# The second expert's rows are added in memory by accumulating scatters, and the last stage reads one row per token

## The chip, the cores and the metric

One Trainium2 chip, one of its cores. The metric is the device time of the whole program in microseconds (us). The 8192 tokens (4 batches of 2048) have 256 channels each, all in 32-bit floats.

## The reference, cut to what matters

```python
h = _layernorm(x) * (1 + ca) + sa
x = x + ga * attention(h)                       # 4 batches, S = 2048, one head of 128
h = _layernorm(x) * (1 + cb) + sb
shared = (silu(h @ shared_gate.T) * (h @ shared_up.T)) @ shared_down.T
probs = sigmoid(h @ router_w.T + routing_bias)  # 8 experts
scores, indices = top_k(probs, 2); scores /= scores.sum(-1)
combined = sum over the token's 2 experts e of scores[e] * expert_e(h)   # silu(gate) * up, then down
x = x + gb * (shared + combined)
```

Each token thus gets two rows of 256 numbers, one from each of its two experts, and they are summed, multiplied by the gate `gb`, and added to what the shared expert and the residual give.

## The kernel before, in words

The program has two phases. The attention phase takes the first 627 us. In the second phase, `ffn_phase`, a tile is 128 tokens, and there are 64 tiles (`NT`). TensorE (PE) goes through three stages of it:

- 40 steps (`ALL`) of the shared expert. The first 32 (`STEPS`) also turn the rows for the router: VectorE (DVE) chooses two experts for each token and a place for its row in each expert's region of the DRAM tensor `x_rows`, and GpSimd (POOL) scatters each tile twice into it (L1170). Meanwhile SyncE's queue (SP) loads the residual rows (L1811), writes the padding rows from the tile `pad` (L1113), loads the first expert's weights (L1115), and then waits for `free_known` (L1117), which DVE gives after the last place is known. Then it writes eight more blocks of padding (L1120), for which POOL waits (L1173) ahead of the first expert block.
- 135 expert blocks (`NBLK`) of 128 gathered rows, up to one expert after another. For each block POOL loads the rows (`load`, L1180, two blocks ahead, once PE has turned the block before), PE turns them (L827), multiplies by gate and up (L845), turns the product (L835) and multiplies by down (L31 to L33), ScalarE (ACT) scales the result by the token's score into `y` (L1269), and POOL scatters the 128 rows of 1 KB to the DRAM tensor `y_rows` (L1186). Four words ride on each row of `x_rows`: the token's number, the place of its first copy, and two numbers for the score. DVE copies them (`rides`, L1590), and `tell` works out from them whether this is the token's first expert (`is_first`, L1598), which row the result goes to (`goes_to`, L1601) and the score (L1603). The first expert's row goes to row `token`, the second's to row `T + token`, so that `y_rows` has 2T rows and every one is written once; padding rows go to 128 spare rows behind them. In `scatter`, POOL waits for the landing of the previous block's scatter (`y_sent`) and for the scaled result (`y_copied`). SP loads the weights of the next experts in 12 pieces each (L1138).
- 24 further steps (`LATE`) of the shared expert. In them the output is put together in 32 chunks (`CHUNKS`) of two tiles, with eight slots (`SLOTS`). SP loads the first experts' rows of a chunk (L1143), POOL adds the second experts' rows with an accumulating load into the same slot (L1204), DVE multiplies by the gate (`gate_chunk`, L1610) and adds to the rest (`output_chunk`, L1616), and SP stores the chunk (L1153) and loads the one eight further on. The order of these among DVE's work for PE is written out by hand.

The two queues that the change touches are SP's and POOL's. Each engine takes its instructions in the order written.

Of the kernel before, what the change touches and what calls it, by code (L numbers as in the profile page):

```python
# [22 lines left out]
P = 128  # L23
# [921 lines left out]
def ffn_phase(nc, d, out):  # L945
# [20 lines left out]
    RING = d.ring  # L966
    C = 2
    CHUNKS = NT // C
    SLOTS = 8
    PIECE = I  # L970
    PIECES = 6 * W // PIECE
# [2 lines left out]
    with ExitStack() as ctx:  # L974
# [65 lines left out]
        y_sent = [sem("y_sent0"), sem("y_sent1")]  # L1040
        y_copied, ride_done, told = sem("y_copied"), sem("ride_done"), sem("told")
        y_in = [sem(f"y_in{i}") for i in range(SLOTS)]
        y_sum = [sem(f"y_sum{i}") for i in range(SLOTS)]
        gated_done, out_done, stored = sem("gated"), sem("out_done"), sem("stored")

        block = ctx.enter_context(nc.Block())
# [6 lines left out]
        CLOSE = GROUPS - 2  # L1053

        shared_weights = [columns_of(d.w_shared, 3 * W, W * k, n) for k, n in enumerate((I, I, H))]
        y_v = d.y_rows[0:2 * T, :].rearrange("(k t p) h -> k p t h", k=2, p=P)
        half = lambda j, par: j // 2 if isinstance(j, int) else (j - par) // 2

        def at(j):
# [39 lines left out]
        @block.sync  # L1099
        def _(sp):  # L1100
            sp.dma_start(rows[:, :, 0:H], d.mod_d.rearrange("o (b n) -> o b n", b=NB)[:, :, 3 * H:4 * H]
                         .to_broadcast([P, NB, H])).then_inc(gate_loaded, 16)
            for j in range(2):
                for k in range(HC):
                    src = d.mod_d.rearrange("o (b j c p) -> p (o j) c b", b=NB, j=4, c=HC)[:, j + 1, k, :]
                    sp.dma_start(d.mod_cols[:, j, k, :], src, allow_slow_non_contiguous=True).then_inc(gate_loaded, 16)
            for semaphore, value in d.x1_stored:
                sp.wait_ge(semaphore, value)
            for b in range(NB):
                if b not in d.first_half:  # L1110
                    d.load_rows(sp, b)
            sp.wait_ge(d.s_const, d.n_tables)
            sp.dma_start(d.x_rows[d.spare_row:d.spare_row + P * E, :].rearrange("(e p) h -> p e h", p=P),  # L1113
                         d.pad[:].unsqueeze(1).to_broadcast([P, E, ROW])).then_inc(padded, 16)
            sp.dma_start(d.w_all[:, 0, :].bitcast(F32), d.w_parts[1].rearrange("p a n -> p (a n)")  # L1115
                         ).then_inc(d.w_ready, 16)
            sp.wait_ge(free_known, 1)  # L1117
            for e in range(E):
                row = sp.value_load(free_i[0:1, e:e + 1], min_val=0, max_val=d.all_rows - P)
                sp.dma_start(d.x_rows[ds(row, P), :], d.pad[:]).then_inc(padded, 16)  # L1120
            for b in range(NB):
                sp.wait_ge(x_loaded[b], 16)
            sp.wait_ge(gate_loaded, 80)

            sp.wait_ge(plan, PLAN)
            sp.wait_ge(f.xT_mm, ALL)
            sp.wait_ge(gy_done, ALL)
            for i in range(2):
                sp.wait_ge(sent[i], ONCE * (GROUPS // RING))
            sp.wait_ge(d.w_ready, 16)  # L1130
            for e in range(1, E):
                if e >= 2:

                    end = sp.value_load(d.ends_i[0:1, e - 2:e - 1], min_val=0, max_val=NBLK)
                    hold(sp, d, f.y_mm, end + ALL)
                for k in range(PIECES):
                    part, o = k % 2, PIECE * (k // 2)
                    sp.dma_start(d.w_all[:, e % 2, 3 * W * part + o:3 * W * part + o + PIECE].bitcast(F32),  # L1138
                                 d.w_parts[e + 1, :, part, o:o + PIECE]).then_inc(d.w_ready, 16)
                    sp.wait_ge(d.w_ready, 16 * (PIECES * (e - 1) + k + 2))  # L1140

            def load(k):
                sp.dma_start(slots[:, k % SLOTS], y_v[0, :, C * k:C * k + C, :]).then_inc(y_in[k % SLOTS], 16)  # L1143

            sp.wait_ge(f.y_mm, L0)
            for par in range(2):
                sp.wait_ge(y_sent[par], 16 * ((NBLK + 1 - par) // 2))
            for k in range(SLOTS):
                load(k)
            for k in range(CHUNKS):  # L1150
                sp.wait_ge(out_done, k + 1)
                n = C * k
                sp.dma_start(out[n // TB, :, n % TB:n % TB + C, :], Z[:, d.home(n):d.home(n) + C, :]  # L1153
                             ).then_inc(stored, 16)
                if k + SLOTS < CHUNKS:
                    load(k + SLOTS)
            sp.wait_ge(stored, 16 * CHUNKS)

        @block.gpsimd
        def _(pool):  # L1160
            d.set_tables(pool)
            deviations(pool, d, NB - 1)
            for g, (first, size) in enumerate(d.groups):
                pool.wait_ge(rows_ready, first + size)
                pool.wait_ge(placed, 2 * g + 2)
                for i in range(size):
                    for part in range(2):
                        n = STEPS * part + first + i
                        for k in range(2):
                            pool.indirect_dma_start(  # L1170
                                d.x_rows, bass.IndirectOffsetOnAxis(ap=place_i[:, k, n:n + 1], axis=0),
                                h_rows[g % RING][:, part, i, :], None).then_inc(sent[g % RING], 16)
            pool.wait_ge(padded, 16 * (E + 1))  # L1173
            pool.wait_ge(plan, PLAN)
            for i in range(RING):
                pool.wait_ge(sent[i], ONCE * (GROUPS // RING))

            def load(j, par):
                row = pool.value_load(d.table[0:1, 0, at(j)], min_val=0, max_val=d.all_rows - P)
                pool.dma_start(h[:, par, :], d.x_rows[ds(row, P), :]).then_inc(h_in[par], 16)  # L1180

            def scatter(j, par):
                if inside(j - 1, NBLK):
                    hold(pool, d, y_sent[1 - par], 16 * half(j - 1, 1 - par) + 16)
                hold(pool, d, y_copied, j + 1)
                pool.indirect_dma_start(d.y_rows, bass.IndirectOffsetOnAxis(ap=goes_to[:, par, :], axis=0),  # L1186
                                        y[:, par, :], None).then_inc(y_sent[par], 16)

            def step(j, par):
                if inside(j + 2, NBLK):  # L1190
                    pool.wait_ge(ride_done, j + 1)
                    hold(pool, d, f.xT_mm, j + ALL + 1)
                    load(j + 2, par)
                if inside(j - 2, NBLK):
                    scatter(j - 2, par)

            load(0, 0)
            load(1, 1)
            steps(pool, step)
            scatter(NBLK - 2, NBLK % 2)  # L1200
            scatter(NBLK - 1, (NBLK - 1) % 2)
            for k in range(CHUNKS):
                pool.wait_ge(y_in[k % SLOTS], 16 * (k // SLOTS + 1))
                pool.dma_start(slots[:, k % SLOTS], y_v[1, :, C * k:C * k + C, :], accum_op=ALU.add  # L1204
                               ).then_inc(y_sum[k % SLOTS], 16)

        @block.scalar
        def _(act):
# [212 lines left out]
        def _(dve):  # L1421
# [170 lines left out]
            def tell(j, par):  # L1592
# [3 lines left out]
                if inside(j - 2, NBLK):  # L1596
# [1 line left out]
                dve.tensor_tensor(is_first[:, par:par + 1], ride[:, par, 1:2], d.block_rows[:, at(j)],  # L1598
                                  ALU.is_equal).then_inc(told, 1)
                dve.wait_ge(told, 3 * j + 1)  # L1600
                dve.scalar_tensor_tensor(out=goes_to[:, par, :], in0=is_first[:, par:par + 1], scalar=-float(T),  # L1601
                                         in1=ride[:, par, 0:1], op0=ALU.mult, op1=ALU.add).then_inc(told, 1)
                dve.scalar_tensor_tensor(out=score[:, par:par + 1], in0=is_first[:, par:par + 1],  # L1603
                                         scalar=ride[:, par, 3:4], in1=ride[:, par, 2:3],
                                         op0=ALU.mult, op1=ALU.add).then_inc(told, 1)

            def gate_chunk(k):
                dve.wait_ge(y_sum[k % SLOTS], 16 * (k // SLOTS + 1))
                gate = rows[:, C * k // TB, 0:H].unsqueeze(1).to_broadcast([P, C, H])
                dve.tensor_tensor(slots[:, k % SLOTS], slots[:, k % SLOTS], gate, ALU.mult).then_inc(gated_done, 1)  # L1610

# [88 lines left out]
def constants(nc, d, sb, sem, E, NBLK):  # L1700
# [29 lines left out]
    def set_tables(pool):  # L1730
# [3 lines left out]
            allow_small_or_imprecise_dtypes=True).then_inc(d.s_const, 1)  # L1734
        count(c.numbers[:], 1, NBLK, 0, 0)
        count(c.own_rows[:], P, NBLK, 0, 1)
        count(d.tokens[:], P, d.NT, P * d.NT, 1)
        pool.memset(d.pad[:, 0:H], 0.0).then_inc(d.s_const, 1)
        count(d.pad[:, H:H + 1], 1, 1, 2 * P * d.NT, 1)
        pool.memset(d.pad[:, H + 1:H + 2], -1.0).then_inc(d.s_const, 1)  # L1740
        pool.memset(d.pad[:, H + 2:H + 4], 0.0).then_inc(d.s_const, 1)
        pool.wait_ge(d.s_const, d.n_tables)
# [5 lines left out]
def layer(nc, x, mask, cT_in, wmod, wqkv, wo, shared_gate, shared_up, shared_down, router_w, router_bias,  # L1748
# [5 lines left out]
    TOP = 2  # L1754
# [16 lines left out]
    d.x1 = nc.dram_tensor("x1", (T, H), F32, kind="Internal").ap()  # L1771
    d.x_rows = nc.dram_tensor("x_rows", (d.all_rows, d.row), F32, kind="Internal").ap()
    d.mod_d = nc.dram_tensor("mod_d", (1, NB * 4 * H), F32, kind="Internal").ap()
    d.y_rows = nc.dram_tensor("y_rows", (TOP * T + P, H), F32, kind="Internal").ap()
    d.w_parts = nc.dram_tensor("w_parts", (E + 1, P, 2, 3 * d.piece), F32, kind="Internal").ap()
    one_row = lambda a: a.rearrange("p a b -> p (a b)")
    d.matrices = [one_row(a) for a in (shared_gate, shared_up, shared_down)]
# [90 lines left out]
```

## Time and profile before

| | |
|---|---|
| time, median of 3 runs | 1666.78 us (1666.2 to 1669.41) |
| time of the profiled execution | 1667.44 us |
| its span, first to last instruction | 1665.8 us |
| PE busy | 1635.1 us, 98% |
| DVE, ACT, POOL busy | 65%, 49%, 37% |
| granted clock of TensorE, mean | 0.996 |
| DMA | 189.83 MB moved |

The profiled execution took 1.6 us more than its span, for what lies around it. Idle time of an engine other than the one that sets the pace costs nothing by itself. A time "to landing" is that from the issue of a DMA to its completion. The DMA share is the mean busy share of the core's 16 DMA engines, and it can read a little above 1.

### The profile page before, as it was taken

The page shows a single profiled execution, that of the slowest core. Times are in us where ns is not written, and L with a number is a line of the kernel's source. Part 1 is how long each engine was busy: PE and PEld are TensorE (multiplying, and loading weights), DVE is VectorE, ACT ScalarE, POOL GpSimd, SP SyncE. Part 2 cuts the span into 40 slices and gives each one's busy share as a digit, 9 for nine tenths or more (in the row PEclk, how much of TensorE's full clock was granted, in tenths as well). Part 3 has the DMA queues.
Part 4 walks back from the last instruction along what each step waited for, and adds up shares of the span by engine and source line. Part 5 has one row for each costly group of instructions (what it writes and reads, how often), then busy time and mean ns, then how long its engine had stood idle before and what let it go on. Part 6 is the DMA issues. An engine that isn't in the chain of part 4 may idle for free.

```text
span 1665.8 us, 35834 instructions
## 1 busy us (share of the span) xinstructions
PE 1635.1 (98%) x10891; PEld 1471.0 (88%) x10892; DVE 1078.1 (65%) x2600; ACT 814.5 (49%) x1595; POOL 617.6 (37%) x685
## 2 busy tenths in 40 slices
PE   8999999999999999999989999999999999999998
PEld 7799999999999997888878888888888888888887
DVE  6777787778777876788774444444444444444688
ACT  5565665656655555555443333333333333334554
POOL 2544335433522101465662333333333333333331
PEclk9999999999999999999999999999999999999999
DMA  3233433344344516122233223133223432111896
GB/s 127 83 114 129 132 130 125 115 140 131 111 136 162 211 56 222 57 93 84 91 116 100 72 89 95 57 114 113 84 82 111 123 105 78 54 54 51 199 251 164
DMA packets 110770, 189.83 MB, mean 114 GB/s; under 512 B 15124, under 2 KB 75156, under 8 KB 110424
## 3 DMA queue, kind: packets, MB, share of 16 engines
q1 hardware_dynamic: 81480, 125.40, 23.2%
q0 software_dynamic: 27808, 61.12, 13.0%
q10 hardware_dynamic: 1392, 2.10, 0.3%
q8 instruction: 58, 0.95, 0.2%
q14 instruction: 32, 0.26, 0.1%
HBM read 106.60 MB, written 81.97 MB: 113 GB/s over the span
## 4 chain that ended last, share of the span: by engine, by line
PE 56%; DVE 5%; ACT 1%; issue 0%; DVEq 0%; ACTq 0%
PE f_bank L845 33%; PE f_bank L31 5%; PE f_bank L33 5%; PE f_bank L32 5%; PE f_bank L835 5%; PE f_bank L827 3%; DVE f_prod L888 1%; DVE f_aT_lo L882 0%; DVE f_xT_lo L877 0%; ACT w_all L1220 0%; ACT more_rows L1220 0%; DVE w_all L1454 0%; DVE Z L1460 0%; DVE w_all L1425 0%; DVE more_rows L1425 0%
## 5 line engine op out<-in xcount | busy, mean ns | idle before, releaser
L845 PE MATMUL f_bank<-w_all,f_xT_hi 128*128 x1080 | 350.6, 405 | 0.7 <-issue 0.4
L888 DVE TENSOR_TENSOR f_prod<-f_silu_g,f_bank 128x512 f32<-128x512 f32 x199 | 136.7, 687 | 206.1 <-PE f_bank L845 205.9
L882 DVE TENSOR_TENSOR f_aT_lo<-f_bank,f_aT_hi 128x512 fp32r<-128x512 f32 x199 | 137.1, 689 | 159.1 <-ACT f_aT_hi L869 159.1
L845 PEld LDWEIGHTS f_bank<-w_all,f_xT_hi 128*128 128x128 f32 x1080 | 193.0, 188 | 38.7 <-issue 2.0
L1269 ACT ACTIVATE more_rows<-f_bank,score 128x256 f32<-128x256 f32 x135 | 64.2, 475 | 328.0 <-PE f_bank L33 326.3
L1180 POOL DMA_DIRECT2D more_rows<-x_rows x135 | 74.8, 554 | 379.9 <-PE f_bank L827 366.5
L845 PE MATMUL f_bank<-w_all,f_xT_lo 128*128 x540 | 212.8, 394 | 0.0
L869 ACT ACTIVATE f_aT_hi<-f_bank 128x512 fp32r<-128x512 f32 x199 | 117.9, 593 | 137.9 <-PE f_bank L835 137.9
L845 PE MATMUL f_bank<-w_shared,f_xT_hi 128*128 128x512 f32 x512 | 181.8, 431 | 0.0
L690 DVE TENSOR_REDUCE bmax<-s_pair 128x1 f32<-128x512 f32 (+1 forms) x192 | 166.4, 867 | 14.0 <-PE s_pair L33 10.7
L403 ACT ACTIVATE pT_hi<-t_pair 128x512 fp32r<-128x512 f32 (+1 forms) x192 | 135.7, 747 | 78.1 <-PE t_pair L549 76.5
L873 ACT ACTIVATE f_silu_g<-f_bank 128x512 f32<-128x512 f32 x199 | 118.6, 596 | 111.4 <-PE f_bank L845 111.2
L709 DVE TENSOR_TENSOR pT_lo<-t_pair,pT_hi 128x512 fp32r<-128x512 f32 (+1 forms) x192 | 160.1, 862 | 16.1 <-ACT pT_hi L403 14.1
L396 ACT ACTIVATE prob<-s_pair,negmax 128x1024 f32<-128x1024 f32 x128 | 141.6, 1113 | 55.2 <-DVE negmax L702 55.2
L1186 POOL DMA_INDIRECT y_rows<-more_rows,goes_to x135 | 136.3, 1010 | 85.1 <-issue 64.5
L33 PE MATMUL f_bank<-w_all,f_aT_lo 128*128 x540 | 151.2, 280 | 0.0
L32 PE MATMUL f_bank<-w_all,f_aT_hi 128*128 x540 | 150.6, 279 | 0.0
L31 PE MATMUL f_bank<-w_all,f_aT_hi 128*128 x540 | 150.6, 279 | 0.0
L31 PE MATMUL o_bank<-pT_hi,v_hi 128*128 128x256 f32 x512 | 145.9, 285 | 0.0
L33 PE MATMUL o_bank<-pT_hi,v_lo 128*128 128x256 f32 x512 | 144.0, 281 | 0.0
L32 PE MATMUL o_bank<-pT_lo,v_hi 128*128 128x256 f32 x512 | 143.7, 281 | 0.0
L549 PE MATMUL t_pair<-ident,prob 128*128 128x128 f32 x1024 | 132.9, 273 | 2.2 <-ACT prob L396 2.2
(258 smaller groups left out, 4154.6 us busy)
## 6 DMA issues: line engine op xcount, KB each, us to landing
w_all<-w_parts SPq DMA_DIRECT2D x84, 256.0 KB, 2.7
more_rows<-x_rows POOLq DMA_DIRECT2D x135, 130.0 KB, 2.4
w_parts<-piece_hi SPq DMA_DIRECT2D x27, 512.0 KB, 2.6
w_parts<-piece_raw SPq DMA_DIRECT2D x27, 512.0 KB, 3.5
XS<-in_x SPq DMA_DIRECT2D x32, 256.0 KB, 2.9
XR<-in_x SPq DMA_DIRECT2D x32, 256.0 KB, 2.7
x<-XR SPq DMA_DIRECT2D x32, 256.0 KB, 4.4
Z<-x SPq DMA_DIRECT2D x4, 2048.0 KB, 11.1
```

The lines of the kernel that those rows point to most:

```text
L31: pe.matmul(out, l_hi, r_hi, start=first, stop=False)
L32: pe.matmul(out, l_hi, r_lo, start=False, stop=False)
L33: return pe.matmul(out, l_lo, r_hi, start=False, stop=last)
L396: act.activation(prob[:, c, PAIR * h:PAIR * h + PAIR], s_pair[h][:], ACT.Exp, bias=negmax[:, c:c + 1], accum_out=esum[:, G % 2, c, h:h + 1 ...
L403: act.activation(pT_hi[:, r:r + 4 * n, P * c:P * c + P], t_pair[:, 512 * i:512 * (i + n)].rearrange("p (k q) -> p k q", q=P), ACT.Copy).th ...
L549: mm = pe.transpose(t_pair[:, 512 * i + P * k:512 * i + P * k + P], prob[:, c, o:o + P], ident[:])
L690: dve.tensor_reduce(bmax[:, c, i:i + 1], ap, AX_X, ALU.max).then_inc(max_done, 1)
L709: dve.tensor_tensor(pT_lo[o], t_pair[:, 512 * i:512 * (i + n)].rearrange("p (k q) -> p k q", q=P), pT_hi[o].bitcast(F32), ALU.subtract).th ...
L845: mm = pe.matmul(out[:, 0:I], l, w, start=(c == 0 and k == 0), stop=(c == HC - 1 and k == 2))
L882: dve.tensor_tensor(flat(aT_lo, par), a_bank[:, 0:I], flat(aT_hi, par).bitcast(F32), ALU.subtract).then_inc(f.aT_lo_done, 1)
L888: dve.tensor_tensor(prod[:, par, :], silu_g[:, par, :], u_bank[:, 0:I], ALU.mult).then_inc(f.prod_done, 1)
L1186: pool.indirect_dma_start(d.y_rows, bass.IndirectOffsetOnAxis(ap=goes_to[:, par, :], axis=0), y[:, par, :], None).then_inc(y_sent[par], 16)
```

## The change

`y_rows` now has T rows (and the 128 spare ones). SP fills it with zeros ahead of the expert blocks: 16 DMAs (`ZEROS`) of 512 rows, each waited for before the next is issued, and one for the spare rows. They stand in SP's queue between the load of the first expert's weights and the wait for `free_known`. Every scatter of the expert blocks adds to the row that is there instead of writing it, and both experts of a token go to row `token`; POOL waits for the zeros ahead of the first block's steps. In the last stage the accumulating loads are gone from POOL's queue, and DVE waits for SP's load instead. The token numbers and the number of the spare rows, set by constants, change accordingly. `is_first` still chooses the score.

```diff
+    ZEROS = 16
-        y_sum = [sem(f"y_sum{i}") for i in range(SLOTS)]
+        zeroed = sem("zeroed")
-        y_v = d.y_rows[0:2 * T, :].rearrange("(k t p) h -> k p t h", k=2, p=P)
+        y_v = d.y_rows[0:T, :].rearrange("(t p) h -> p t h", p=P)
@@ SP, behind L1115
+            for k in range(ZEROS):
+                sp.dma_start(y_v[:, NT // ZEROS * k:NT // ZEROS * (k + 1), :],
+                             d.pad[:, 0:H].unsqueeze(1).to_broadcast([P, NT // ZEROS, H])).then_inc(zeroed, 16)
+                sp.wait_ge(zeroed, 16 * k + 16)
+            sp.dma_start(d.y_rows[T:T + P, :], d.pad[:, 0:H]).then_inc(zeroed, 16)
             sp.wait_ge(free_known, 1)
@@ SP, load(k) of the last stage
-                sp.dma_start(slots[:, k % SLOTS], y_v[0, :, C * k:C * k + C, :]).then_inc(y_in[k % SLOTS], 16)
+                sp.dma_start(slots[:, k % SLOTS], y_v[:, C * k:C * k + C, :]).then_inc(y_in[k % SLOTS], 16)
@@ POOL, scatter
                 pool.indirect_dma_start(d.y_rows, bass.IndirectOffsetOnAxis(ap=goes_to[:, par, :], axis=0),
-                                        y[:, par, :], None).then_inc(y_sent[par], 16)
+                                        y[:, par, :], None, compute_op=ALU.add).then_inc(y_sent[par], 16)
@@ POOL
             load(1, 1)
+            pool.wait_ge(zeroed, 16 * ZEROS + 16)
             steps(pool, step)
             scatter(NBLK - 2, NBLK % 2)
             scatter(NBLK - 1, (NBLK - 1) % 2)
-            for k in range(CHUNKS):
-                pool.wait_ge(y_in[k % SLOTS], 16 * (k // SLOTS + 1))
-                pool.dma_start(slots[:, k % SLOTS], y_v[1, :, C * k:C * k + C, :], accum_op=ALU.add
-                               ).then_inc(y_sum[k % SLOTS], 16)
@@ DVE, tell
-                dve.scalar_tensor_tensor(out=goes_to[:, par, :], in0=is_first[:, par:par + 1], scalar=-float(T),
-                                         in1=ride[:, par, 0:1], op0=ALU.mult, op1=ALU.add).then_inc(told, 1)
+                dve.tensor_copy(goes_to[:, par, :], ride[:, par, 0:1]).then_inc(told, 1)
@@ DVE, gate_chunk
-                dve.wait_ge(y_sum[k % SLOTS], 16 * (k // SLOTS + 1))
+                dve.wait_ge(y_in[k % SLOTS], 16 * (k // SLOTS + 1))
@@ constants
-        count(d.tokens[:], P, d.NT, P * d.NT, 1)
+        count(d.tokens[:], P, d.NT, 0, 1)
-        count(d.pad[:, H:H + 1], 1, 1, 2 * P * d.NT, 1)
+        count(d.pad[:, H:H + 1], 1, 1, P * d.NT, 1)
-    d.y_rows = nc.dram_tensor("y_rows", (TOP * T + P, H), F32, kind="Internal").ap()
+    d.y_rows = nc.dram_tensor("y_rows", (T + P, H), F32, kind="Internal").ap()
```

## Rows read from the trace of the kernel before

**Rows 1.** The page's busy times by engine.
```profile
PE 1635.1 (98%) x10891; PEld 1471.0 (88%) x10892; DVE 1078.1 (65%) x2600; ACT 814.5 (49%) x1595; POOL 617.6 (37%) x685
```

**Rows 2.** Windows: PE, PEld, DVE, ACT, POOL busy, granted clock, DMA share, GB/s.
```profile
900.00:1540.00 640.00, 639.30 (x3940) 566.16 (x3939) 293.77 (x918) 242.78 (x529) 204.68 (x261) 1.00 0.29 87
1550.00:1640.00 90.00, 90.00 (x557) 79.70 (x556) 74.87 (x143) 49.57 (x111) 37.12 (x31) 1.00 1.07 247
1645.00:1661.70 16.70, 15.21 (x94) 12.76 (x92) 14.37 (x27) 4.91 (x11) 0.00 (x0) 1.00 0.37 109
```

**Rows 3.** Timeline of POOL over two expert blocks: start us, duration us.
```profile
1201.64 0.55 POOL L1180 DMA_DIRECT2D more_rows<-x_rows  x1 [2.78 <-PE f_bank L827]
1202.64 1.01 POOL L1186 DMA_INDIRECT y_rows<-more_rows,goes_to  x1 [0.44 <-issue]
1206.50 0.55 POOL L1180 DMA_DIRECT2D more_rows<-x_rows  x1 [2.85 <-PE f_bank L827]
1207.56 1.01 POOL L1186 DMA_INDIRECT y_rows<-more_rows,goes_to  x1 [0.51 <-issue]
```

**Rows 4.** Timeline of all engines, same blocks: first users of loaded rows, and the scaling.
```profile
1204.84 0.17 DVE L1590 COPY ride<-more_rows 128x4 f32<-128x4 f32 x1 [0.19 <-DVE score L1603]
1205.04 0.25 PEld L827 LDWEIGHTS f_bank<-ident,more_rows 128*128 128x128 f32 x2
...
1205.20 0.47 ACT L1269 ACTIVATE more_rows<-f_bank,score 128x256 f32<-128x256 f32 x1 [2.50 <-PE f_bank L33]
```

**Rows 5.** DMA, 900 to 1545 us: queue packets, MB, share; issues, count, median landing.
```profile
q0 software_dynamic: 12624, 34.76, 17.0%
...
w_all<-w_parts SPq DMA_DIRECT2D x80, 256.0 KB, 2.7
more_rows<-x_rows POOLq DMA_DIRECT2D x129, 130.0 KB, 2.4
y_rows<-more_rows,goes_to POOLq DMA_INDIRECT x133, 2.5
```

**Rows 6.** Line L1186, the scatter: landing times.
```profile
DMA to landing us min/median/max: 2.4/2.5/3.9
```

**Rows 7.** DMA, 1552 to 1650 us: POOL's queue; issues of both loads.
```profile
q0 software_dynamic: 8704, 8.39, 56.9%
...
w_all<-y_rows POOLq DMA_DIRECT2D x32, 256.0 KB, 6.7
w_all<-y_rows SPq DMA_DIRECT2D x28, 256.0 KB, 5.4
```

**Rows 8.** Line L1204 (accumulating): duration ns, landing; then L1143's (plain) landing.
```profile
L1204 POOL DMA_DIRECT2D w_all<-y_rows x32: 1189/1192/2712, 1552.7 to 1642.8; - x32
...
DMA to landing us min/median/max: 4.3/6.7/12.6
...
DMA to landing us min/median/max: 2.7/5.4/9.8
```

**Rows 9.** Timeline of SP's queue between first weights and last padding.
```profile
640.31 2.84 SPq L1115 DMA_DIRECT2D w_all<-w_parts  x1
849.77 8.23 SPq L1120 DMA_DIRECT2D x_rows<-pad  x8
```

**Rows 10.** Tile pad: landing of the nine DMAs that read it.
```profile
DMA to landing us min/median/max: 1.8/2.0/15.7
```

**Rows 11.** Line L1115, the first expert's weights, 3 MB: landing.
```profile
DMA to landing us min/median/max: 17.3/17.3/17.3
```

**Rows 12.** Timeline of POOL: last row scatter and first block load.
```profile
871.07 0.96 POOL L1170 DMA_INDIRECT x_rows<-more_rows,place_i  x1 [0.30 <-issue]
...
875.20 0.60 POOL L1180 DMA_DIRECT2D more_rows<-x_rows  x1 [3.17 <-issue]
```

**Rows 13.** Line L1610: its waits. Then the last instruction of DVE.
```profile
  DMA w_all<-y_rows: 0.6, 1
...
1662.63 0.69 DVE L1616 TENSOR_TENSOR Z<-Z,w_all 128x512 f32<-128x512 f32 x1
```

## The prediction, made before the changed kernel was run

> **What bounds the kernel now.** I read the busy times first: PE is busy for 1635.1 of 1665.8 us, DVE for 65%, POOL for 37% [rows 1]. Shares over the whole span hide stages, so the windows come next. Over the expert blocks PE is busy for 639.30 of 640 us at full clock, in the last stage for 90.00 of 90 us although the DMA engines are saturated there (share 1.07), and only in the last 16.7 us does it stand still, for 16.7 - 15.21 = 1.5 us [rows 2]. PE sets the pace wherever this change acts, and nothing on the `y_rows` path holds it up today. What can be won is therefore small, and the question is whether an added cost breaks through the slack that covers it. So the third view is the timeline of POOL within a block: the period is 1206.50 - 1201.64 = 4.86 us, and POOL's order in it is load, scatter, and 2.8 us of idling until PE has turned the next block [rows 3].
>
> I take 0.2%, 3.3 us, as what a measurement of this kernel can tell from no change.
>
> **The zeros.** SP issues the load of the first weights at 640.31 [rows 9]; it lands 17.3 us later, at 657.6 [rows 11], and the new DMAs go through the same queue behind it. SP's next issue is at 849.77 [rows 9], so there are 849.8 - 657.6 = 192 us of idle queue, 12.0 us for each of 16 zeroing DMAs. Price of one: a padding block of 128 rows lands in 2.0 us (the median) and 1024 rows at once in 15.7 us, beside the big loads [rows 10]. A zeroing DMA has 512 rows. From below, 2.0 us for the first 128 rows and three times the 0.42 us of engine time that 128 rows cost (next part) give 3.3 us; from above, half of 15.7 is 7.9 us. Sixteen take 53 to 126 us, and I take 4 us each, 64 us: done at about 722 us. Even the upper end, 784 us, leaves 66 us. The cover is SP's wait for `free_known`; PE reads nothing from DRAM in this stretch, and only POOL's scatters to `x_rows` share the DMA engines, which have room. POOL's new wait comes behind `load(1)`, after 875.20, and passes at once [rows 12]. Without the cover POOL has 875.20 - 872.03 = 3.2 us between its last scatter's issue and the first block load, and what goes beyond lands on the first expert block and on PE. Cost 0.
>
> **The accumulating scatter** is the disputed term, as the trace has none. What it has is the accumulating load of 256 rows. POOL issues that in 1189 ns [rows 8], against 0.55 us for a plain load of 128 rows [rows 3]: per row the same, 4.6 and 4.3 ns. The scatter's issue should stay near 1.01 us, between 1.01 (no effect) and twice that; POOL idles for 2.8 us a block, so either is hidden.
>
> On the DMA engines: from 900 to 1545 us POOL's queue moved 129 loads and 133 scatters, 262 DMAs, in 17.0% of 645 us [rows 5]: 0.42 us of all 16 engines and 12624/262 = 48 packets for 128 rows. The 32 accumulating loads took 56.9% of 98 us [rows 7]: 1.74 us and 8704/32 = 272 packets for 256 rows, that is 0.87 us for 128 rows, and about a packet a row where plain ones carry several. So accumulation doubles the engine time: 0.45 us more per scatter, from 2.5 to 2.95 us of landing. A second way: the fastest accumulating load landed in 4.3 us and the fastest plain one of equal size in 2.7 us [rows 8]; half of the 1.6 us for half of the rows gives 3.3 us. Bounds: 2.5 us, no effect [rows 6], and 6.7 us, the median landing of accumulating loads of twice the size on saturated engines [rows 7]. I take 3.1 us, between the two estimates, as the engines are far from saturated here (share 0.29) [rows 2].
>
> What a longer landing meets: the scatter issued at 1202.64 lands at 1205.1 now. The next is issued at 1207.56, and what POOL does between the end of the load (1206.50 + 0.55) and that is about 0.51 us [rows 3], so a landing up to 1207.05, 4.4 us after issue, changes nothing. Behind that wait stands the next `load`; PE and DVE take rows at 1205.04 and 1204.84, and the load, issued at 1201.64, lands 2.4 us later, at 1204.04: 0.8 us of cover [rows 3 to 5]. A single late scatter may thus eat 2.8 us of POOL's idling and 0.8 us of this before PE notices. A lasting one may not: scatters are serialised by `y_sent`, so the period is the larger of 4.86 us and landing + 0.51 us, and the break-even is 4.35 us. At 3.1 us there are 1.2 us left. Where weight pieces flow at the same time, the slowest plain scatter landed in 3.9 us [rows 6]; with 0.6 us more it is at 4.5 us, 0.15 us beyond, and over a burst of 12 pieces of some 2.7 us, 32 us or 7 blocks, that sums to 1 us, inside the 2.8 us. ACT and DVE wait for the scatter of two blocks before, with a period more. Cost 0.
>
> There is a rule in the Trainium skill that speaks against the change. The page "HBM Reference", section Latency, gives an HBM access 0.2 us on average and 2 us at high load. If the eight rows that each of 16 DMA engines handles were read and written strictly in turn, the page's average would add 1.6 us, an estimate of 4.1 us, still under the break-even; its high-load figure would add 16 us and make the kernel slower by far. No row here shows which holds for rows in DRAM; this is the first rival.
>
> **The last stage.** 32 accumulating loads leave (each 1.19 us of POOL and 1.74 us of the DMA engines, share from 1.07 to about 0.5). DVE waits for them once, for 0.6 us, in the whole stage [rows 13], and PE never. DVE's order and work stay. Off the path: gain 0. SP's load takes 5.4 us at the median even on saturated engines [rows 7] and is issued eight chunks ahead. At the very end DVE finishes at 1662.63 + 0.69 = 1663.32 [rows 13] and the span ends 2.5 us later with the last store; DMAs of half its size land in 2.0 to 2.5 us at the median on engines with room [rows 5, 10], so emptier engines give 0 to 0.4 us. I take 0.2 us. `goes_to` as a copy: DVE has a 0.17 us copy of this size [rows 4] in place of an operation of about the same length, off the path: 0.
>
> **Sum**, on the profiled execution's 1667.44 us (span 1665.8 and 1.6 around it; 0.7 above the median of the runs): 1667.44 + 0 (zeros) + 0 (scatters) - 0.2 (end) = 1667.2; against the median of the runs, 1666.78 - 0.2 = 1666.6 us. I predict 1666.6 us, no change.
>
> **Rivals.**
> - *Accumulation to DRAM row by row* (the slower side). Mechanism: each row's read has to come back before it is written, and the scatter's landing passes 4.35 us for good; from then on `y_sent` sets the period, and each 0.1 us costs 0.1 x 133 = 13 us. An extra of 0.3 us for each of eight rows gives 2.5 + 2.4 = 4.9 us, a period of 5.4 us and (5.41 - 4.86) x 133 = 73 us: 1740 us. The upper bound of 6.7 us gives (7.21 - 4.86) x 133 = 313 us: 1979 us. For it: a packet per row, the unknown DRAM side, and that the serial wait leaves no way to overlap. Against it: the accumulating loads' extra is 1.6 us for sixteen rows an engine, 0.1 us each, and none is needed beyond 0.23 us each ((4.35 - 2.5)/8). A mild form, in weight bursts only, would cost 5 to 15 us. Chance 0.13.
> - *The zeros come late.* If each took 15.7 us, they would end at 657.6 + 251 = 909 us, 59 us behind SP's present issue at 849.77; POOL's slack at that point is 3.2 us, so some 56 us go to PE: 1722 us. It begins beyond 12.0 us each. Against it: half the rows and idle engines. Chance 0.02.
> - *The relieved DMA engines do speed up the last stage.* The most there is to win: the whole 1.5 us of PE idling in the last 16.7 us and 0.4 us of the last store, 1.9 us, for 1664.9 us. That PE was busy 90.00 of 90 us at a share of 1.07 speaks against more. It counts as no change; a faster result of over 3.3 us would need something the profile doesn't show. Chance of that 0.05.
>
> **How the numbers follow.** No change 0.80 (the forecast with its small gains), slower 0.15 (0.13 + 0.02), faster 0.05. The likeliest case alone spans 1664.9 to 1669.4 us, from the last rival's gain to the slowest of the runs before. The range goes down to 1664.0 and up to 1673.0, to take in part of the burst form; what it leaves out is the lasting rival, the late zeros, and a gain without a known source, under 0.2 together.
>
> **What would show it.** Right: PE busy about 639 of 640 us over the blocks and a period of 4.86 us; the scatter's landing near 3 us, below 4.35, with some 144 packets each; issue near 1.0 us; zeroing DMAs ending before 800 us; in the last stage a DMA share near 0.5 to 0.7 with PE still at 90 of 90 us. Wrong: POOL waiting on its own scatters in the chain of waits, PE idle before L827 or L845 with the block loads late, or a period above 4.86 us; SP's padding issue later than 850 us; DVE and PE closer together at the end than now.

## The result: 24 us slower, and the profile after

| | before | after |
|---|---|---|
| time, median of 6 runs each | 1666.8 us (1664.99 to 1669.41) | 1690.73 us (1688.43 to 1691.54) |
| time of the profiled execution, its span | 1667.44, 1665.8 us | 1692.51, 1690.9 us |
| first to last scatter of the blocks | 894.6 to 1547.2 us | 895.5 to 1573.1 us |
| last scatter to the end of the span | 118.6 us | 117.8 us |

The ratio is 1.014, with a 95% interval of 1.0127 to 1.0153. The spans differ by 25.1 us. Of these, 0.9 us lie ahead of the first scatter, 677.6 - 652.6 = 25.0 us between first and last scatter, and -0.8 us behind. The loss is in the expert blocks.

The windows of the changed kernel, in the columns of [rows 2], show the same: the blocks, the last stage, and the last 16.7 us before PE ends.

```profile
900.00:1540.00 640.00, 629.91 (x3795) 547.59 (x3794) 290.14 (x884) 232.19 (x505) 274.55 (x254) 1.00 0.43 85
1575.00:1665.00 90.00, 90.00 (x558) 79.74 (x557) 74.97 (x143) 49.49 (x111) 0.00 (x0) 1.00 0.54 166
1670.30:1687.00 16.70, 15.00 (x93) 12.58 (x91) 14.41 (x28) 4.74 (x10) 0.00 (x0) 1.00 0.25 89
```

The number of matmuls says more than PE's busy share: 3795 in 640 us against 3940. That is 3.7% fewer, though busy time fell by only 1.5%. The profile counts part of the lost time as busy: for the same 10891 matmuls PE's busy time rose from 1635.1 [rows 1] to 1651.3 us.

```profile
PE 1651.3 (98%) x10891; PEld 1473.2 (87%) x10892; DVE 1085.2 (64%) x2600; ACT 814.8 (48%) x1595; POOL 662.3 (39%) x653
```

In the last stage the accumulating loads are gone and the DMA share has halved, and PE is busy 90.00 of 90 us as before.

The page's chain that ended last now runs through the scatters. Before, it was 56% PE and had no DMA in it.

```profile
PE 28%; DMA 23%; issue 6%; DVE 5%; ACT 1%; POOLq 1%; POOL 0%; DVEq 0%; ACTq 0%
```

The scatter's line, then DMA from 900 to 1570 us, answering to [rows 5, 6]:

```profile
L1193 POOL DMA_INDIRECT y_rows<-more_rows,goes_to x135: 1545/1595/1659, 895.5 to 1573.1; - x135
its engine sat idle before it (us, times) until:
  DMA y_rows<-more_rows,goes_to: 259.1, 113
...
who waited for it (us, times):
  POOL y_rows L1193: 279.3, 121
  DVE is_first L1602: 20.0, 23
...
DMA to landing us min/median/max: 3.5/3.9/5.1
...
q0 software_dynamic: 25254, 34.63, 30.3%
```

Issue rose from 1.01 to 1.60 us and landing from 2.5 to 3.9 us. Taking 130 block loads out of POOL's queue, at the 48 packets and 0.42 us that loads and scatters had on average before, leaves (25254 - 6240)/133 = 143 packets and (203 - 55)/133 = 1.1 us of all engines for a scatter, against 48 and 0.42 us; these are estimates from the queue's sums. POOL now waits for its own previous scatter at 113 of 135 blocks, and DVE at 23, in `tell`.

The chain of waits over three blocks while weight pieces are being loaded shows what is around a landing (start us, us, what):

```profile
1111.78 4.93 DMA y_rows<-more_rows,goes_to
1116.70 0.02 issue
1116.73 0.02 POOLq L39
1116.74 0.07 issue
1116.81 0.03 POOLq L38
1116.84 0.04 issue
1116.88 0.02 POOLq L39
1116.90 0.78 issue
1117.68 4.85 DMA y_rows<-more_rows,goes_to
...
1123.43 4.87 DMA y_rows<-more_rows,goes_to
```

`hold` is a wait for a semaphore (L38) followed by an increment of another (L39). Between landing at 1116.70 and the next issue at 1117.68 there are 0.98 us: the end of the first `hold`, the second one, and 0.78 us in which POOL waits for nothing that the profile shows, taken here as the preparation of the scatter. The blocks alternate between two buffers; for the other one it is 1123.43 - 1122.53 = 0.9 us. The period here is 1117.68 - 1111.78 = 5.9 us, a full microsecond over the 4.86 us that PE needs. In the whole stage 34 scatters took more than 4.2 us to land, all but one of them while weight pieces were being loaded, and the periods behind them exceed 4.86 us by 30.7 us in sum; the 100 others fall short of it by 4.3 us in sum. Away from the weight pieces POOL's timeline, answering to [rows 3], is:

```profile
1202.49 1.59 POOL L1193 DMA_INDIRECT y_rows<-more_rows,goes_to  x1 [1.58 <-DMA y_rows<-more_rows,goes_to]
1205.04 0.57 POOL L1187 DMA_DIRECT2D more_rows<-x_rows  x1 [0.96 <-PE f_bank L827]
1207.10 1.60 POOL L1193 DMA_INDIRECT y_rows<-more_rows,goes_to  x1 [1.48 <-DMA y_rows<-more_rows,goes_to]
1209.86 0.58 POOL L1187 DMA_DIRECT2D more_rows<-x_rows  x1 [1.17 <-PE f_bank L827]
1211.89 1.59 POOL L1193 DMA_INDIRECT y_rows<-more_rows,goes_to  x1 [1.45 <-DMA y_rows<-more_rows,goes_to]
```

Its periods are 4.61 and 4.79 us: the chain is just quick enough, and catches up by 0.25 and 0.07 us in these two blocks.

Where the delay comes to PE, the windows show the stretch with the pieces, and one pause with the clock behind it:

```profile
1110.00:1180.00 70.00, 66.09 (x385) 55.78 (x384) 30.58 (x91) 23.38 (x51) 28.29 (x26) 0.99 0.50 115
...
1170.00:1175.00 5.00, 4.81 (x28) 4.00 (x28) 2.18 (x7) 1.84 (x4) 2.20 (x2) 1.00 0.54 122
1175.00:1180.00 5.00, 3.08 (x13) 2.24 (x12) 1.68 (x6) 1.34 (x3) 2.18 (x2) 0.81 0.56 135
1180.00:1185.00 5.00, 5.00 (x29) 4.33 (x29) 1.22 (x5) 1.41 (x3) 1.60 (x1) 0.85 0.50 119
```

```profile
1171.93 1.59 POOL L1193 DMA_INDIRECT y_rows<-more_rows,goes_to  x1 [4.74 <-ACT more_rows L1273]
1173.16 0.97 POOL L1187 DMA_DIRECT2D more_rows<-x_rows  x1
...
1177.32 0.43 PE L827 MATMUL f_bank<-ident,more_rows 128*128 128x128 f32 x2 [1.73 <-DMA more_rows<-x_rows]
```

From 1175.6 PE waited 1.73 us for the rows of a block whose load stood behind a late scatter in POOL's queue. The granted clock was 0.81 and 0.85 of full in the two windows of 5 us from 1175 on, a mix of its two levels, and (0.19 + 0.15) x 5 = 1.7 us went there too.

The zeros, in SP's queue, answering to [rows 9], and their landing:

```profile
644.01 60.43 SPq L1120 DMA_DIRECT2D y_rows<-pad  x16
707.00 0.33 SPq L1123 DMA_DIRECT2D y_rows<-pad  x1
850.17 8.72 SPq L1127 DMA_DIRECT2D x_rows<-pad  x8
...
DMA to landing us min/median/max: 2.9/2.9/15.8
```

They end at about 709 us, and SP's next issue is at 850.17, 0.4 us later than before. The first landed after 15.8 us, behind the weights' load, at 659.8; the other fifteen took (707.0 - 659.8)/15 = 3.1 us each.

### The profile page after: what moved, and what is told of

It reads as the page before. It is cut to its first block, busy times and chain, and to the rows that moved or that the text cites. A ratio compares the mean times of both kernels' runs of the same rounds, so it can differ in the third digit from the quotient of the medians.

```text
span 1690.9 us, 35820 instructions
## 1 busy us (share of the span) xinstructions
PE 1651.3 (98%) x10891; PEld 1473.2 (87%) x10892; DVE 1085.2 (64%) x2600; ACT 814.8 (48%) x1595; POOL 662.3 (39%) x653
## 4 chain that ended last, share of the span: by engine, by line
PE 28%; DMA 23%; issue 6%; DVE 5%; ACT 1%; POOLq 1%; POOL 0%; DVEq 0%; ACTq 0%
DMA y_rows<-more_rows,goes_to 22%; PE f_bank L845 16%; PE f_bank L835 2%; PE f_bank L31 2%; PE f_bank L33 2%; PE f_bank L32 2%; PE f_bank L827 2%; DVE f_prod L888 1%; DVE f_aT_lo L882 0%; DVE f_xT_lo L877 0%; ACT w_all L1224 0%; POOLq L1067 0%; DMA more_rows<-x_rows 0%; ACT more_rows L1224 0%; DVE w_all L1458 0%
## 5 line engine op out<-in xcount | busy, mean ns | idle before, releaser
L1193 POOL DMA_INDIRECT y_rows<-more_rows,goes_to x135 | 215.3, 1595 | 297.8 <-DMA y_rows<-more_rows,goes_to 259.1
L873 ACT ACTIVATE f_silu_g<-f_bank 128x512 f32<-128x512 f32 x199 | 118.6, 596 | 119.0 <-PE f_bank L845 118.8
L835 PE MATMUL f_bank<-ident,f_prod 128*128 128x128 f32 x796 | 120.6, 274 | 3.7 <-DVE f_prod L888 3.7
```

The source lines that it names most:

```text
L835: mm = pe.transpose(a_bank[:, P * c:P * c + P], prod[:, par, P * c:P * c + P], d.ident[:])
```

## The experiments

The theories: **A**, the chain: each scatter waits for the landing of the one before, and landing plus the gap to the next issue exceeds PE's period. **B**, the engines: the many packets delay block loads and weight pieces. **C**, elsewhere: the zeros or the new last stage. The kernel before ran beside each group, with medians of 1666.57, 1667.33 and 1667.02 us.

**One word undone.**

```diff
-                                        y[:, par, :], None, compute_op=ALU.add).then_inc(y_sent[par], 16)
+                                        y[:, par, :], None).then_inc(y_sent[par], 16)
```

> The changed kernel with the one word undone that makes the scatter accumulate (both experts write the same row, so the second one's row stands alone; zeros, shorter y_rows and the last stage without accumulating loads stay). Theory A (the chain: each scatter waits for the landing of the one before, and the accumulating scatter's landing of 3.9 us plus some 0.95 us to the next issue is at the period of 4.86 us or above it): landing back to 2.5 us, issue 1.0 us, no change to the kernel before, 1666 to 1668 us. Theory B (the accumulating packets hold up block loads and weight pieces on the DMA engines): the same. Theory C (the cost is in the zeros or in the new last stage): stays near 1690 us.

Measured: 1666.31 us, ratio 1.0001 (0.9991 to 1.0010). Landing 2.5 us, issue 1.00 us. All of the loss comes with the accumulation of the scatter; C falls, and the shorter last stage gains nothing. A and B expected the same here.

**The zeros alone, twice over**, in the kernel before:

```diff
+            for k in range(2 * ZEROS):
+                sp.dma_start(<tiles of both halves of y_rows>, <zeros>).then_inc(zeroed, 16)
+                sp.wait_ge(zeroed, 16 * k + 16)
```

> The kernel before with 32 zeroing DMAs of all 2T rows, one after another, and one for the spare rows, twice what the change adds, and nothing else. Theories A and B: hidden behind SP's wait for the places; at 3.9 us each they end at about 644 + 32 x 3.9 = 770 us, 80 us before SP's next issue; 1666 to 1668 us. Theory C: slower by 10 us or more.

Measured: 1665.08 us, ratio 0.9996 (0.9986 to 1.0005). The last of the 33 was issued at 757.92 us. Hidden, as the prediction had it.

**Accumulation without two experts meeting in one row:** `zeros_only` and `compute_op=ALU.add` in the scatter.

> zeros_only with the scatter accumulating, still into 2T rows of which each is written once, and with the accumulating loads of the last stage kept. Theories A and B: all of the loss, 1688 to 1693 us, with the landing at 3.9 us, since it lies in the scatter and not in two experts meeting in one row. If it is the meeting in one row or the missing accumulating loads that cost: 1667 us.

Measured: 1691.87 us, ratio 1.0157 (1.0136 to 1.0179), landing 3.9 us. The whole loss, with each row written once. It is the kind of the scatter that costs, not the meeting in a row.

**Same scatters, shorter chain.** This tells A from B:

```diff
+    d.y_rows = [nc.dram_tensor(f"y_rows{i}", (T + P, H), F32, kind="Internal").ap() for i in range(2)]
...
-                if inside(j - 1, NBLK):
-                    hold(pool, d, y_sent[1 - par], 16 * half(j - 1, 1 - par) + 16)
+                if inside(j - 2, NBLK):
+                    hold(pool, d, y_sent[par], 16 * half(j, par))
                 hold(pool, d, y_copied, j + 1)
-                pool.indirect_dma_start(d.y_rows, ...
+                pool.indirect_dma_start(d.y_rows[par], ...
```

> The changed kernel with two zeroed tensors of T rows; blocks of even number add to the one, of odd number to the other, and each scatter waits only for the one two blocks before. The last stage adds the second tensor with accumulating loads as the kernel before did. Scatters have the same length and the DMA engines the same work or more. Theory A: with two periods (9.7 us) for a landing of 3.9 to 5.1 us the chain is far from binding, and the time comes back to 1666 to 1669 us. Theory B: the contention is the same, 1688 us or more.

Measured: 1667.68 us, ratio 1.0006 (0.9997 to 1.0016). POOL's timeline and the scatter's landing:

```profile
1204.37 0.56 POOL L1190 DMA_DIRECT2D more_rows<-x_rows  x1 [2.40 <-PE f_bank L827]
1205.43 1.60 POOL L1196 DMA_INDIRECT y_rows<-more_rows,goes_to  x1 [0.49 <-issue]
1209.21 0.56 POOL L1190 DMA_DIRECT2D more_rows<-x_rows  x1 [2.18 <-PE f_bank L827]
...
DMA to landing us min/median/max: 3.6/3.9/5.0
```

Issue and landing are as long as in the changed kernel, and the DMA share in the blocks is 0.44 against 0.43. In the blocks only the wait for the directly preceding landing is gone, and with it the loss; in the last stage the accumulating loads are back, for the second tensor. A stands; B as a delay of other transfers falls.

**The weight pieces made thin:**

```diff
+                    n = PIECE if e == 1 else 16
-                    sp.dma_start(d.w_all[..., o:o + PIECE], d.w_parts[..., o:o + PIECE])
+                    sp.dma_start(d.w_all[..., o:o + n], d.w_parts[..., o:o + n])
```

> The changed kernel with the weight pieces of the experts from the third on cut to 16 of 512 columns each (same DMAs, same waits, 8 KB instead of 256 KB; those experts compute with stale weights). If the chain binds only while weight pieces share the DMA engines (landing 4.6 to 5.1 us against 3.9): landing 3.9 us nearly everywhere, chain period 4.8 to 4.9 us, most of the 24 us gone, 1667 to 1673 us. If it binds everywhere alike: 1685 us or more.

Measured: 1667.24 us, ratio 0.9999 (0.9990 to 1.0009). The scatter's line:

```profile
L1194 POOL DMA_INDIRECT y_rows<-more_rows,goes_to x135: 1552/1600/1674, 895.2 to 1548.5; - x135
its engine sat idle before it (us, times) until:
  DMA y_rows<-more_rows,goes_to: 128.7, 82
```

POOL still waits for its own landings at 82 blocks, 128.7 us in all, and it costs nothing measurable: at a landing of 3.9 us and a gap of 0.9 us the chain's 4.8 us fit into 4.86 us. The loss comes in the stretches with weight pieces, where landing is 4.5 us at the median and 4.9 us at most from 1110 to 1180 us, and up to 5.1 us in the whole run. The contention does matter, but as a longer landing within the chain. The Trainium skill ("DMA: Bandwidth & Descriptors", Issuing engines are not separate DMA queues) states that DMAs of different issuers interleave on the same 16 engines. The landings of 4.5 us beside SP's pieces and 3.9 us without them agree with that.

**The two waits in the other order:**

```diff
+                hold(pool, d, y_copied, j + 1)
                 if inside(j - 1, NBLK):
                     hold(pool, d, y_sent[1 - par], 16 * half(j - 1, 1 - par) + 16)
-                hold(pool, d, y_copied, j + 1)
```

> The changed kernel with the two waits ahead of each scatter in the other order, the scaled result first and the previous scatter's landing last, so that less stands between landing and issue. Theory A: the gap of some 0.9 us shrinks by 0.2 to 0.3 us, the chain gains that much slack in every block, and the time falls to 1672 to 1683 us. If the gap is the time of the last wait and the issue alone: unchanged, 1689 to 1692 us.

Measured: 1675.68 us, ratio 1.0054 (1.0038 to 1.0071): 15 of the 24 us back, with landing unchanged (3.5, 3.9, 5.1 us). POOL waits for its own landing at 74 blocks and DVE at 5. The chain of waits has the gap:

```profile
1303.03 5.06 DMA y_rows<-more_rows,goes_to
...
1308.90 4.91 DMA y_rows<-more_rows,goes_to
...
1314.62 4.94 DMA y_rows<-more_rows,goes_to
```

Between landing and issue there are 1308.90 - 1308.09 = 0.81 us and 1314.62 - 1313.81 = 0.81 us, in place of 0.98 and 0.90. The gap shrank by 0.13 us on average, less than the 0.2 to 0.3 us expected; over 134 blocks that is 17 us, close to the 15 us that came back. So the gap is part of the price at nearly its full length. It is the faster of the two forms run that add both experts to one row of one tensor, and it is still slower than the kernel before.

**Half of the rows:**

```diff
-                pool.indirect_dma_start(d.y_rows, ...(ap=goes_to[:, par, :], axis=0), y[:, par, :], ...
+                pool.indirect_dma_start(d.y_rows, ...(ap=goes_to[0:64, par, :], axis=0), y[0:64, par, :], ...
```

> The changed kernel with scatters of 64 rows instead of 128 (the other 64 rows of every block are left out). It sizes the landing: if it grows by the row, it falls from 3.9 to about 2.7 to 3.0 us and POOL's issue from 1.6 to about 0.9 us; if accumulation adds a fixed time, landing stays above 3.4 us. Theory A: either way well under the break-even, 1666 to 1668 us.

Measured: 1665.97 us, ratio 0.9991 (0.9982 to 1.0001). Landing 3.2 us and issue 1.46 us, both above what a cost by the row would give, and the landing below the 3.4 us of a fixed one: a good part of the addition comes at once, the rest does not.

**The chain doubled without accumulation**, in the kernel before:

```diff
+                pool.indirect_dma_start(<same rows, same data>).then_inc(once, 16)
+                hold(pool, d, once, 16 * j + 16)
                 pool.indirect_dma_start(...).then_inc(y_sent[par], 16)
```

> The kernel before, nothing accumulating, with each scatter issued twice in a row to the same rows, the second one after the first has landed. It doubles the chain and adds only 0.42 us of engine time a block. Theory A: period = 2 x 2.5 us of landing and two gaps of 0.5 to 0.95 us, 6.0 to 6.9 us, that is (6.0 to 6.9 - 4.86) x 133 = 150 to 270 us more, 1820 to 1940 us. Theory B: 1667 us or a few more.

Measured: 1928.39 us, ratio 1.1565 (1.1542 to 1.1588). POOL's timeline, the scatter's landing and the window of the blocks:

```profile
1209.05 0.98 POOL L1187 DMA_INDIRECT y_rows<-more_rows,goes_to  x1 [1.25 <-DMA y_rows<-more_rows,goes_to]
1212.26 0.96 POOL L1190 DMA_INDIRECT y_rows<-more_rows,goes_to  x1 [2.23 <-DMA y_rows<-more_rows,goes_to]
1213.51 0.58 POOL L1181 DMA_DIRECT2D more_rows<-x_rows  x1 [0.28 <-issue]
1215.54 0.99 POOL L1187 DMA_INDIRECT y_rows<-more_rows,goes_to  x1 [1.46 <-DMA y_rows<-more_rows,goes_to]
...
DMA to landing us min/median/max: 2.4/2.4/3.9
...
900.00:1800.00 900.00, 726.91 (x3970) 592.67 (x3969) 314.65 (x927) 254.09 (x536) 332.76 (x394) 0.97 0.26 82
```

First to last scatter is 1808.3 - 897.7 = 910.6 us, 6.80 us a block; (6.80 - 4.87) x 134 = 259 us, and the time rose by 261 us. In the timeline the gaps behind the two landings of 2.4 us are 0.8 and 0.9 us, a period of 1215.54 - 1209.05 = 6.49 us; the mean over all blocks also holds slower landings, of up to 3.9 us. The chain sets the time by its own length, at a DMA share of 0.26.

**What accumulation adds, sized** (one run each, so that only landing and issue are read): plain scatters of 64 rows in `zeros_only`, and accumulating ones of 128 rows of half the width.

```diff
-                                        y[:, par, :], None).then_inc(y_sent[par], 16)
+                                        y[0:64, par, :], None).then_inc(y_sent[par], 16)
```

> zeros_only with plain scatters of 64 rows instead of 128 (the other 64 rows of every block are left out). Beside half_rows (accumulating, 64 rows: issue 1.46 us, landing 3.2 us) it separates what accumulation adds at once from what it adds by the row. If the issue's 0.6 us is fixed: plain issue 0.85 to 0.95 us here, and landing 2.2 to 2.4 us, so that accumulation adds 0.8 to 1.0 us at 64 rows and 1.4 us at 128. If it all grows by the row: issue near 1.2 us is impossible, and the addition at 64 rows would be half of 1.4 us, landing 2.5 us. Time unchanged, 1664 to 1669 us.

```diff
-                pool.indirect_dma_start(d.y_rows, ..., y[:, par, :], None, compute_op=ALU.add)
+                pool.indirect_dma_start(d.y_half, ..., y[:, par, 0:H // 2], None, compute_op=ALU.add)
```

> The changed kernel with accumulating scatters of 128 rows of 128 numbers (512 bytes) into a zeroed tensor of that width; the results of the experts are left out of the output. If the landing's growth is by the row (one packet each): issue 1.6 us and landing 3.6 to 3.9 us, time above 1675 us. If it is by the byte: landing about 3.2 us, as with 64 rows, and 1666 to 1669 us.

| scatter | issue us | landing us, median |
|---|---|---|
| plain, 64 rows of 1 KB | 0.92 | 2.3 |
| plain, 128 rows of 1 KB | 1.01 | 2.5 |
| accumulating, 64 rows of 1 KB | 1.46 | 3.2 |
| accumulating, 128 rows of 512 B | 1.60 | 3.4 |
| accumulating, 128 rows of 1 KB | 1.60 | 3.9 |

`narrow_rows` took 1667.76 us: with a landing of 3.4 us (4.6 at most) nothing is lost. Its landing lies between the two cases of its expectation. `plain_half` took 1671.14 us in its one run, above its expected range and 4 us above the kernel before beside it. Its trace shows where most of that went:

```profile
1199.22 0.55 POOL L1187 DMA_DIRECT2D more_rows<-x_rows  x1 [5.96 <-issue]
1201.72 0.43 PE L827 MATMUL f_bank<-ident,more_rows 128*128 128x128 f32 x2 [1.86 <-DMA more_rows<-x_rows]
...
1200.00:1205.00 5.00, 3.09 (x8) 2.36 (x9) 1.12 (x2) 1.01 (x3) 2.40 (x3) 0.72 0.28 70
```

One block load was issued late, with no landing of a scatter ahead of it; PE waited 1.86 us for its rows, and the granted clock was 0.72 and 0.94 in the two windows of 5 us from 1200 on, (0.28 + 0.06) x 5 = 1.7 us. Why POOL was late there stays open. Accumulation adds 0.54 us of issue at 64 rows and 0.59 us at 128, so nearly all of that is fixed. In landing it adds 0.9 us at 64 rows and 1.4 us at 128. Halving the rows takes 0.7 us off and halving their width 0.5 us, and halving the rows halves the bytes too; so most of what it saves comes with the bytes, not with the number of packets.

## Why the prediction was wrong

The prediction was 1666.6 us, no change, 1664 to 1673 us; the time was 1690.7 us. The step that failed is the cost of 0 for the accumulating scatter: its landing was put at 3.1 us where 3.9 us were measured, and the break-even of the chain at 4.35 us where it is 3.9 us. The loss took the path of the first rival, through `y_sent`, in the form it named as mild ("in weight bursts only, would cost 5 to 15 us"), and was larger, 24 us. That row-by-row reading and writing is what lengthens the landing was not shown.

- **What bounds the kernel, and what it asked:** right. There was nothing to win, and the question was whether an added cost breaks through its cover.
- **The zeros hidden:** right; double the number cost nothing. The 4 us for each were too many: the first landed 15.8 us after its issue, behind the weights' load, and the others took 3.1 us each, so that they ended at 709 and not 722 us.
- **The last stage at 0:** right. `plain_scatter` stands at 1.0001, and the DMA share fell from 1.07 to 0.54. **The end at -0.2 us:** not shown. Behind the last scatter the span was 0.8 us shorter in the changed kernel, but in `plain_scatter`, with the same last stage, it was 118.7 us against 118.6 before.
- **The issue "should stay near 1.01 us":** wrong, 1.60 us. It was carried over from direct loads, where cost per row was the same with and without accumulation. For the indirect form accumulation adds some 0.55 us at once. As an occupation of POOL that was hidden, as forecast; but landing counts from the start of issue, and there the 0.6 us were left out. The range for the issue, up to twice, held it; the landing never got it.
- **The landing of 3.1 us:** wrong, 3.9 us, the term that was sized too small. The first estimate, 2.95 us, took 0.45 us of engine time; measured is 1.1 - 0.4 = 0.7 us. With the issue, 2.5 + 0.6 + 0.7 = 3.8 us, nearly the 3.9 us; this sum is an estimate. The packet count was right (143 for 144).
- **The break-even of 4.35 us:** wrong, the wait that was misread. It took the 0.51 us between the end of a load and a scatter's issue as the gap after a landing. But those 0.51 us were seen when all waits had passed long before; when the landing is what POOL waits for, both `hold`s and the scatter's preparation come behind it, 0.9 to 1.0 us. The true break-even is 4.86 - 0.95 = 3.9 us, and the true landing is 3.9 us. The prediction's "1.2 us left" was 0.
- **The bursts:** wrong through these two. It had 0.15 us over the edge for 7 blocks, 1 us in sum, inside 2.8 us of idling. Measured are periods of mostly 5.2 to 6.3 us, up to 1.4 us over PE's, for three to six blocks at a time, and little to catch up with in between (4.3 us in sum). 25 us over seven bursts of weight pieces are 3.6 us for each; 3.5 to 5.2 us pile up in one. `thin_weights` shows that without the bursts nothing is left of the loss, and `copied_first` that shortening the gap returns 15 us.
- **The rule weighed there:** the Trainium skill ("HBM Reference", Latency) has an average access of 0.2 us and 2 us at high load. Taken once for each of eight rows in turn, the average gave an estimate of 4.1 us, nearer to the measured 3.9 us than my 3.1 us; the high-load figure, with 16 us more, is far off. The mechanism isn't shown by that: 0.6 us of the 1.4 us are issue, and the addition grew from 0.9 to 1.4 us for twice the rows.

What stays open is what held POOL up once in `plain_half`, how the 0.8 us of landing beyond the issue splits into reading, adding and writing, and whether a wait attached to the scatter itself would bring the gap down further, which was not tried.

## What to carry to other kernels

Before lengthening an operation that waits for its own predecessor, add up the whole loop, landing plus everything the engine does between the semaphore and the next issue, and compare it with the period; a gap read while the waits pass at once can be too short, here 0.5 for 0.95 us. Test it at the slowest landing, where other traffic runs, and ask what slack is left to recover afterwards: a loop at the edge turns every burst into lost time, while 128.7 us of waiting inside the period cost nothing. Where two results of one row are to be added, keeping plain writes, and doing the addition in a stage where it held nobody up, was cheaper here (1666.8 against 1690.7 us): there PE was busy for 90.00 of 90 us even at a DMA share of 1.07.

## What the runs showed of the hardware

- An accumulating indirect DMA of 128 rows of 1 KB to DRAM took 1.60 us to issue and 3.9 us to land, against 1.01 and 2.5 us for the plain one; by the estimate above it went in 143 packets instead of 48, with 1.1 us of the 16 engines' time instead of 0.42 us. Of the issue, 0.54 us (64 rows) and 0.59 us (128 rows) came with accumulation. Beside 256 KB weight pieces landing was up to 5.1 us.
- The landing was 3.9 us whether each row was added to once (`add_2T`) or twice.
- Between the landing of a scatter that POOL waited for and the next issue there were 0.90 to 0.98 us with a second `hold` behind that wait, and 0.81 us without it.
- Around and after a pause of 1.73 us PE was granted 0.81 and 0.85 of its clock in two windows of 5 us, and around and after one of 1.86 us (`plain_half`) 0.72 and 0.94; in the window ahead, with a pause of 0.19 us, it had 1.00.
